# A two-layer graph network on one core: the read-back of the spread columns moves behind the weight loads of a half-head, and the split of the weight sums moves ahead of the last operations on h

## The diff under test

`spread` is cut in two. The store of the columns stays where it was, at t = `spread_at` (7 in most half-heads, 13 in u = 1). The wait for the store and the read-back are a new function, `spread_back`, that runs at t = `last` (13), behind the loads of W1 and W2 of that half-head and ahead of `load_stats` of the next one. In u = 1, where both stand at t = 13 or ahead of the loop, they follow each other as before. `sum_low` on VectorE moves from t = 13 to t = 12, behind `weights_low` and ahead of `h_elu`, `h_low` and `w2_low` of that step; in u = 0 it stays at t = 14. `sum_high` on ScalarE moves from the end of step t = 12 to its beginning, ahead of `h_biased`.

```diff
@@ spread
             sp.dma_start(ab_dram[par].rearrange("a (t p) -> p a t", p=P), ab[par][:],
                          allow_slow_non_contiguous=True).then_inc(m_abs, 16)
+
+        def spread_back(sp, v, par):
+
             sp.wait_ge(m_abs, v * 16 + (16 + S))
             sp.sem_inc(m_sp, 1)
             sp.dma_start(ab_rows[par][:], ab_dram[par].partition_broadcast(P)).then_inc(m_abr[par], 16)
@@ sp_pair
                     spread(sp, 2, 0)
+                    spread_back(sp, 2, 0)
...
                     if t == spread_at:
                         spread(sp, reg(sp, u + 2), j)
+                    if spread_at is not None and t == last:
+                        spread_back(sp, reg(sp, u + 2), j)
@@ dve_pair
                         weights_low(dve, at, j + 1, low, par)
+                    if t == (sum_at + 1 if first else sum_at):
+                        sum_low(dve, at, j + 1, par)
                     if s is not None and not first:
...
                         w2_low(dve, at, j, w2_at[t])
-                    if t == sum_at + 1:
-                        sum_low(dve, at, j + 1, par)
@@ act_pair
                     k, i, s = t - 1, t - 7, p_at.get(t)
+                    if t == sum_at:
+                        sum_high(act, at, j + 1, par)
                     if 0 <= i < KT:
                         h_biased(act, at, j, i)
...
-                    if t == sum_at:
-                        sum_high(act, at, j + 1, par)
```

## The program it belongs to

```python
def gat_layer(x, W, a_s, a_d, b, edge_index, concat):
    h = (x @ W).reshape(n, H, C)
    alpha_s = jnp.einsum('nhc,hc->nh', h, a_s)
    alpha_d = jnp.einsum('nhc,hc->nh', h, a_d)
    e = jax.nn.leaky_relu(alpha_s[src] + alpha_d[dst], NEG_SLOPE)
    m = jax.ops.segment_max(e, dst, num_segments=n)
    e = jnp.exp(e - m[dst])
    denom = jax.ops.segment_sum(e, dst, num_segments=n)
    alpha = e / (denom[dst] + EPS)
    out = jax.ops.segment_sum(h[src] * alpha[:, :, None], dst, num_segments=n)
    ...
h = gat_layer(x, W1, a_src1, a_dst1, b1, edge_list, concat=True)   # 8 heads
h = jax.nn.elu(h)
out = gat_layer(h, W2, a_src2, a_dst2, b2, edge_list, concat=True) # 1 head
```

## Baseline

| | before |
|---|---|
| time, median of 3 runs | 1810.25 us (1810.1 to 1811.12) |
| the profiled execution's own time | 1809.84 us |
| its span | 1807.7 us |
| PE busy | 1766.7 us (98%) |
| DVE busy | 1379.8 us (76%) |
| ACT busy | 779.5 us (43%) |
| granted TensorE clock, mean | 0.996 |

### Profiler output for the unedited kernel

The page is one execution under the profiler, slowest core; times in us unless marked ns, Lnnn a source line. Parts: engine busy times, 40 slices in busy tenths (PEclk is TensorE's granted clock), DMA queues, the critical chain, the costliest instruction groups (busy, mean ns, idle before and its releaser), DMA issues.

```text
span 1807.7 us, 24920 instructions
## 1 busy us (share of the span) xinstructions
PE 1766.7 (98%) x8764; PEld 1185.5 (66%) x8764; DVE 1379.8 (76%) x2448; ACT 779.5 (43%) x1206; POOL 2.3 (0%) x11
## 2 busy tenths in 40 slices
PE   7999999899999999999999999999999999999999
PEld 3444445757576676858585776758576766789659
DVE  8989768858778787787878787787778777678821
ACT  3677135725244344435353444444353443458220
POOL 0000000000000000000000000000000000000000
PEclk9999999999999999999999999999999999999999
DMA  7453120322241413222233414232241314301001
GB/s 265 132 147 90 48 71 35 111 75 79 82 127 35 136 37 116 65 89 82 71 91 114 134 25 127 56 96 74 77 110 59 99 35 138 131 13 39 9 28 70
DMA packets 129087, 154.32 MB, mean 85 GB/s; under 512 B 21528, under 2 KB 97864, under 8 KB 126672
## 3 DMA queue, kind: packets, MB, share of 16 engines
q1 hardware_dynamic: 126848, 146.55, 27.0%
q10 hardware_dynamic: 2128, 6.29, 0.9%
HBM read 145.91 MB, written 6.91 MB: 85 GB/s over the span
## 4 chain that ended last, share of the span: by engine, by line
PE 75%; DVE 10%; DMA 6%; ACT 4%; issue 4%; SPq 0%; DVEq 0%; ACTq 0%
PE ps L1833 24%; PE ps L1866 15%; PE ps L1853 14%; PE ps L1727 11%; DMA ab_dram<-ab 4%; PE ps L2006 3%; PE ps L2014 3%; PE ps L1778 2%; DMA w_raw<-in_L_gnn_W_dram 2%; DVE w_low L882 1%; ACT h_high L1470 1%; DVE tb L833 1%; DVE w_low L877 1%; DVE h_low L898 1%; DVE work L893 1%
## 5 line engine op out<-in xcount | busy, mean ns | idle before, releaser
L1833 PE MATMUL ps<-p_high,xh 128*128 128x512 f16 x720 | 273.6, 380 | 2.2 <-DVE work L869 2.2
L1833 PE MATMUL ps<-p_low,xh 128*128 128x512 f16 x720 | 273.2, 380 | 0.0
L1833 PE MATMUL ps<-p_high,xl 128*128 128x512 f16 x720 | 273.1, 379 | 0.0
L1727 PE MATMUL ps<-dst_hot,src_hot 128*128 128x512 f16 x1024 | 224.7, 382 | 11.9 <-DVE dst_hot L709 6.1
L1853 PE MATMUL ps<-z_high,w_high 128*128 128x512 f32 x576 | 225.7, 392 | 5.9 <-DVE w_low L877 4.8
L1853 PE MATMUL ps<-z_high,w_low 128*128 128x512 f32 x576 | 224.2, 389 | 0.0
L1853 PE MATMUL ps<-z_low,w_high 128*128 128x512 f32 x576 | 224.2, 389 | 0.0
L1727 PEld LDWEIGHTS ps<-dst_hot,src_hot 128*128 128x128 f16 x1024 | 100.6, 98 | 135.5 <-DVE src_hot L707 7.0
L1441 ACT ACTIVATE z_high<-work 128x512 fp32r<-128x512 f32 x96 | 60.6, 631 | 236.6 <-DVE work L869 236.6
L1866 PE MATMUL ps<-w_high,h_high 128*128 128x512 f32 x760 | 150.8, 340 | 1.1 <-DVE w_low L882 1.1
L1866 PE MATMUL ps<-w_high,h_low 128*128 128x512 f32 x760 | 147.8, 337 | 0.0
(11 more groups left out here) (246 smaller groups left out, 2827.2 us busy)
## 6 DMA issues: line engine op xcount, KB each, us to landing
w_raw<-in_L_gnn_W_dram SPq DMA_DIRECT2D x192, 384.0 KB, 3.7
wv<-in_L_gnn_W_dram SPq DMA_DIRECT2D x48, 384.0 KB, 3.7
mask_half<-mask_dram SPq DMA_DIRECT2D x14, 1024.0 KB, 8.1
as_row<-logit_rows SPq DMA_DIRECT2D x16, 512.0 KB, 6.1
ab_rows<-ab_dram SPq DMA_DIRECT2D x15, 512.0 KB, 4.9
arow<-in_L_gnn_a_src_dram SPq DMA_DIRECT2D x8, 384.0 KB, 4.8
arow<-in_L_gnn_a_dst_dram SPq DMA_DIRECT2D x8, 384.0 KB, 5.9
xt<-in_x_dram ACTq DMA_DIRECT2D x1, 3072.0 KB, 22.8
```

Of the source, the lines that this page charges most:

```text
L1727: mm = pe.matmul(ps[:, b, :], src_hot[:, c % RING, b * P:(b + 1) * P], dst_hot[:, c % RING, :], start=(j == 0), stop=(j == CG - 1))
L1833: mm = pe.matmul(bank[(k + 1) % 2], a[:, s, kk], b[j][:, s, :], start=(s == 0 and n == 0), stop=(s == NT - 1 and n == 2))
```

## Timing with the edit

Run time went down by 0.55%.

The changed kernel takes 1800.85 us (median of 4 runs, 1800.25 to 1803.11) where the kernel before took 1810.68 us beside it (4 runs, 1810.1 to 1813.11): ratio 0.9945, 95% interval 0.9928 to 0.9963, that is 9.8 us less. In a later and larger comparison, with 6 and 19 runs on one chip, the same two kernels took 1802.16 and 1809.26 us: ratio 0.9960, interval 0.9942 to 0.9977, 7.1 us less. The two traces differ by 6.8 us (spans 1807.7 and 1800.9 us, both at a mean granted clock of 0.996).

The account below looks back on a forecast made before the run. TensorE was taken to bound the first layer, nearly always fed. Of a ceiling of 6.9 + 2 = 8.9 us about 5.5 was taken: 1810.25 - 5.5 = 1804.8 us, range 1801.5 to 1809.8.

Parts of the forecast that it names:

- The ceiling: First layer, half-head time above 81.15 us: 6.9 us in u = 3 to 13 plus 2 us, mostly u = 1; 8.9 us.
- the last sum: Whole kernel: about 5.5 us of the 8.9 us won, other causes keeping some; 1810.25 - 5.5 = 1804.8 us.
- The DMA engines move nothing, so these loads can run there: Mid half-head, during SyncE's 10.34 us store of 4 KB: the engines are idle, so W1 and W2 loads fit there.
- about 3 us earlier: Opening of the next half-head: the weight sums' low part comes about 3 us earlier, ahead of two or three VectorE operations.
- The rival: Loads queue behind the store, landing no earlier; late read-back costs a microsecond in twelve half-heads: 1814 us; slower 0.06.

## Looking back

### Why the prediction was right about the way and wrong about the size

- **Main cause, shown.** SyncE used to sit for about 10 us in each half-head, waiting for a 4 KB store to land, with the next loads of W1 behind that wait in its program. With the wait and the read-back moved behind those loads in twelve half-heads and nothing else changed, the kernel took 1804.26 us against 1809.26 (ratio 0.9968, 0.9954 to 0.9981), and the eleven half-heads u = 3 to 13 took 895.31 us, the same as with the whole change, where they took 899.51 us before. With only the split of the weight sums moved, it took 1807.59 us (0.9990, 0.9977 to 1.0004).
- **The ceiling was read rightly.** The prediction took as the most that can be won what the half-heads take above the 81.15 us that TensorE's own work needs: 6.9 us in u = 3 to 13, and 2 of the 8.1 us that it read above that in u = 1 and 2. The first gave 4.2 us (899.51 to 895.31). The second gave 2.5 us, in u = 2: from the first matmul of the weight sums of u = 2 to that of u = 3 it was 86.57 us (446.61 to 533.18) and is 84.10 us (446.62 to 530.72). Together with 0.1 us outside this makes the 6.8 us between the traces. The 2.7 us that stay above eleven times 81.15 lie in u = 3, 5, 7 and 8; at the ends of u = 3 and u = 5 the trace puts 0.9 and 0.4 us down to issue.
- **The step that failed is the size in the last sum,** "I take about 5.5 of it", with a range that ends at 1801.5 us. It left 3.4 us of the ceiling of 8.9 to other causes; the traces put the part won at 6.7 us (4.2 and 2.5), so 2.2 stayed. They are 6.8 us apart, at the same granted clock where it fell (0.66 from 269 to 274 us and 0.86 from 358 to 370 us in both), and the comparison with 6 and 19 runs has 7.1 us. The first comparison, of four runs each, has 9.8 us (median 1800.85), which is more than the whole ceiling; its interval reaches down to 6.7 us. For what it has beyond 7 us no cause in the two programs was found. Of the four runs after, three had a clock of 0.997 and spans of 1798.1 to 1799.1 us, the fourth 0.996 and 1800.9, so draws of the clock are a likely part of it. That isn't shown, since no clock is on record for the four runs before. In the later comparison the kernel before ran from 1805.03 to 1812.78 us, with spans of 1805.5 us at 0.997 and 1809.1 at 0.995 on average; at equal clock the change was worth 7.1 and 7.5 us there, and 5.0 at 0.996, where it has a single run. The range was worked out from one trace and three runs within 1.0 us, and left no room for this.
- **"The DMA engines move nothing, so these loads can run there" was only half true.** The records do show a share of 0.00 while the store was under way. But a load put there moved at 23 GB/s, and ScalarE got its tile 13.5 us after the store was issued, where it had been 16.4 us. The gain is 3 us and not the 10 us of the wait. It sufficed: of the half-heads u = 9 to 13 none had taken more than 1.1 us above 81.15, and now all take 81.12 or 81.13 us.
- **The sums' parts.** The low part of the weight sums was to come "about 3 us earlier"; in u = 8 it came 4.8 us earlier against TensorE's matmul (4.97 us ahead of it, from 0.14 us). But with the read-back moved alone it was ready in time as well, about 0.35 us ahead, so the new place adds little: 0.7 us in u = 2 (84.82 to 84.10 us) in two traces. The two moves overlap. With the split of the sums moved alone ScalarE still waited 74.8 us for loads (75.3 before), and yet u = 9 to 13 took 406.36 us, where they took 407.98 before and 405.63 with the whole change.
- **The rival didn't come true.** It had the loads queue behind the store and land no earlier, and the late read-back hold up the next terms. The loads did land 3 us earlier; the read-back was issued at 1020.21 us in u = 8, read-backs land 4.7 us after issue (median), and VectorE first used it at 1032.06 us. The one wait for it, 6.5 us in u = 2, is in both traces. Its time of 1814 us didn't follow from its own terms either: a microsecond in each of twelve half-heads is 12 us, which makes 1822.

### What to carry to other kernels

A wait in the program of the engine that issues the loads holds back every load behind it; put the wait behind the loads that are needed first, as long as what it guards still comes in time (here 7 us to spare). Where TensorE is busy 98% of the span, the gain is what its stages take above its own undisturbed work, read from stage starts in the trace, and not the wait that goes away: SyncE's wait for the stores of the first layer fell from 139.6 to 18.8 us, and that was worth about 7 us. If two changes relieve the same limit, time each alone. Before a difference of 3 us is given to the program, compare several runs at the same granted clock.

### What the runs showed that was not expected

- While a store of 4 KB in single 4-byte words was under way, a load of 384 KB beside it moved at 23 GB/s and took 10.6 us to land, where the median load takes 3.9 us. With the store issued from ScalarE's queue the load took 10.2 us, at 30 GB/s. Once the store had landed, the read-back and the loads of the kernel before moved at 254 GB/s together (1002 to 1007.5 us). Whether a store of 4 KB in one piece would slow the loads as well was not tried. In the kernel before, the DMA share in the profile reads 0.00 from 994 to 1002 us, though the store landed only at 1001.24 us and a load issued ahead of it at 997.09, so a share of zero doesn't say that the engines are free. The Trainium skill (DMA: Bandwidth & Descriptors, "Issuing engines are not separate DMA queues") says that DMAs of all issuing engines run on the same 16 engines and interleave; the trace with the store on ScalarE's queue agrees, with 10 us from issue to landing for a load there.
- The mean granted clock over a run of the same kernel was 0.995 to 0.998, and the mean spans went with it, by 3 to 6 us between 0.997 and 0.995. In the traces the difference lies in short stretches. From 269 to 274 us it was 0.66 with the kernel before and with the whole change, and 1.00 with the sums moved alone, whose z of u = 1 then began 3.0 us earlier (360.46 and 363.48 us). From 358 to 370 us it was 0.86 in these three and 0.72 with the read-back moved alone. TensorE had come there partly idle in all four (busy 4.9 of the 7 us before 269, and 4.4 of the 8 us before 363). What decides the draw was not tried.
